# A 4-layer audio tower on 8 cores: high parts of the mixture's hidden layer copied by ScalarE, constant products in late waits of TensorE, new step tables

### What does this kernel compute?

```python
h = _L0_tok_ref(x, ...)                       # signs, 3-tap conv, batch norm: 510 x 64
h = h + _L0_attn_ref(_layernorm(h), ...)      # 8 heads of softmax attention
h = h + _L0_ffn_ref(_layernorm(h), ...)       # "first mixture", below
h = h + _L1_attn_ref(_layernorm(h), ...)      # causal, relu in place of softmax
h = h + _L1_ffn_ref(_layernorm(h), ...)       # 6 experts of three layers, top 2

def _L0_ffn_ref(x, W1, b1, Wg, bg, Wd, bd):   # HID = 256, E = 8
    H = jax.nn.gelu(xf @ W1 + b1, approximate=False)
    probs = jax.nn.softmax((H @ Wg + bg) / TEMP, axis=-1)
    assign = jnp.argmax(probs, axis=-1)
    for e in range(Wd.shape[0]):
        y = H @ Wd[e] + bd[e]
        sel = (assign == e)[:, None]
        out = out + jnp.where(sel, probs[:, e:e + 1] * y, 0.0)
```

### What was edited?

Four things change. DVE's first operation on `hid`, the scaled f16 copy `hid_hi`, becomes an ACT step of its own, `hid_high`, that writes both blocks after both gelus; DVE keeps the subtraction for `hid_lo`. TensorE's table gets `warm@2.7`, `warm@2.3` and `warm@2.13` between late steps of sequences 0 and 1, and the early `warm` steps get other lengths and places. The step `gelu_table`, a one-element gelu that has its function table loaded, moves from the end of ACT's table to a place ahead of `hid@3.0`. The rest of all five tables is in a new order.

```diff
--- before.py
+++ after.py
 
 PE_STEPS = """
-warm@0.54 spread_bn@0.0 xq@0.0 turn_heads@0.0 conv@0.0 warm@0.8 xq@1.0 warm@0.3 turn_head_peaks@0.0 warm@0.21
-spread_heads@0.0 conv@1.0 warm@0.31 xt1@0.0 warm@0.23 z@0.0 warm@0.10 z@0.1 z@0.2 z@0.3 max@0.0 max@0.1 warm@1.19
-max@0.2 warm@1.13 max@0.3 warm@1.5 turn_wo@0.0 warm@1.5 max@0.4 warm@1.8 shift@0.0 warm@1.15 max@0.5 warm@1.3
-scores@0.0 warm@1.11 max@0.6 warm@1.5 scores@0.1 ctx@0.0 fold_model@0.0 max@0.7 scores@0.2 ctx@0.1 shift@0.1 xt1@1.0
...
-scores@3.14 y@2.1 scores@3.15 ctx@3.12 ctx@3.13 ctx@3.14 ctx@3.15 y@2.2 y@2.3 sums@3.0 vo@3.0 e1@0.0 vo@3.1 e1@0.1
-xt4@1.0 vo@3.2 vo@3.3 e2@0.0 e1@0.2 rh@1.0 e1@1.0 e2@0.2 o@0.0 o@0.1 rl@1.0 xt2@3.0 hid@3.0 xt3@2.0 o@0.2 e1@1.1 o@0.3
-zl@2.0 e1@1.2 gate@3.0 y@3.0 vl@2.0 y@3.1 y@3.2 lg@2.0 y@3.3 e2@1.0 lg@2.1 lg@2.2 e2@1.2 lg@2.3 o@1.0 o@1.1 av@2.0
-xt3@3.0 o@1.2 zl@3.0 vl@3.0 o@1.3 lg@3.0 lg@3.1 lg@3.2 xt4@2.0 lg@3.3 rh@2.0 e1@2.0 e1@2.1 av@3.0 e1@2.2 e2@2.0 rl@2.0
-e2@2.2 o@2.0 xt4@3.0 o@2.1 rh@3.0 e1@3.0 o@2.2 e1@3.1 rl@3.0 o@2.3 e1@3.2 e2@3.0 e2@3.2 ol@3.0 ol@3.1 ol@3.2 osum@3.1
...
+vo@3.0 e1@0.0 e1@0.1 vo@3.1 vo@3.2 vo@3.3 xt4@1.0 e1@0.2 e2@0.0 rh@1.0 e1@1.0 warm@2.7 rl@1.0 warm@2.3 e2@0.2 warm@2.13 o@0.0 xt2@3.0 o@0.1
+hid@3.0 e1@1.1 xt3@2.0 o@0.2 o@0.3 zl@2.0 e1@1.2 vl@2.0 gate@3.0 y@3.0 y@3.1 y@3.2 y@3.3 lg@2.0 e2@1.0 lg@2.1 lg@2.2
+e2@1.2 lg@2.3 o@1.0 o@1.1 av@2.0 xt3@3.0 zl@3.0 o@1.2 vl@3.0 lg@3.0 lg@3.1 o@1.3 lg@3.2 xt4@2.0 lg@3.3 rh@2.0 e1@2.0
+e1@2.1 av@3.0 e1@2.2 e2@2.0 rl@2.0 e2@2.2 o@2.0 xt4@3.0 o@2.1 rh@3.0 o@2.2 rl@3.0 e1@3.0 e1@3.1 e1@3.2 o@2.3 e2@3.0
+e2@3.2 ol@3.0 ol@3.1 ol@3.2 osum@3.1
...
 DVE_STEPS = """
-clear@0.0 signs@0.0 bn_pair@0.0 kernel_signs@0.0 heads_first@0.0 heads_peak@0.0 conv@0.0 moments1@0.0 heads_tops@0.0
...
-vo@3.1 vo@3.2 vo@3.3 moments3@2.0 centre3@2.0 moments2@3.0 centre2@3.0 parts3@2.0 parts2@3.0 o@0.0 o@0.1 rl@1.0
-route@1.0 hid@3.0 o@0.2 zl@2.0 gate@3.0 o@0.3 gate_end@3.0 route_end@1.0 y@3.0 vl@2.0 y@3.1 y@3.2 lg@2.0 y@3.3
...
+vo@3.0 y@2.3 vo@3.1 vo@3.2 vo@3.3 moments3@2.0 moments2@3.0 centre3@2.0 centre2@3.0 parts2@3.0 rl@1.0 o@0.0 o@0.1
+parts3@2.0 route@1.0 hid@3.0 o@0.2 o@0.3 gate@3.0 route_end@1.0 gate_end@3.0 zl@2.0 y@3.0 y@3.1 vl@2.0 y@3.2 y@3.3
...
 ACT_STEPS = """
-bn_rows@0.0 xq@0.0 xq@1.0 xt1@0.0 z@0.0 z_whole@0.0 z@0.1 z@0.2 z_whole@0.1 z_whole@0.2 stack@0.0 z@0.3 z_whole@0.3
...
-exp@3.14 second_exp@0.0 exp@3.15 context@3.3 context_high@3.3 e1@0.0 e1@0.1 e2@0.0 xt4@1.0 e1@0.2 e2@0.1 rh@1.0 e2@0.2
-e1@1.0 xt2@3.0 router_exp@1.0 hid@3.0 xt3@2.0 e1@1.1 zl@2.0 gate_exp@3.0 second_exp@1.0 vl@2.0 e1@1.2 lg@2.0 e2@1.0
-lg@2.1 e2@1.1 lg@2.2 e2@1.2 lg@2.3 xt3@3.0 zl@3.0 vl@3.0 lg@3.0 lg@3.1 xt4@2.0 lg@3.2 lg@3.3 rh@2.0 e1@2.0 e1@2.1
-e1@2.2 e2@2.0 e2@2.1 e2@2.2 router_exp@2.0 xt4@3.0 second_exp@2.0 rh@3.0 e1@3.0 e1@3.1 e1@3.2 router_exp@3.0 e2@3.0
-second_exp@3.0 e2@3.1 e2@3.2 gelu_table@3.0 out@3.1 store_last@3.0
...
+context@1.0 context_high@1.0 shift@1.2 exp@1.7 exp@1.8 context@1.1 xt2@0.0 exp@1.9 hid@0.0 xt1@2.0 hid_high@0.0 z@2.0
...
+xt2@1.0 context@2.1 exp@2.10 hid@1.0 hid_high@1.0 shift@2.3 exp@2.11 z@3.2 z@3.3 z_whole@3.2 gate_exp@1.0 context@2.2
...
+xt2@2.0 lg@1.3 exp@3.11 shift@3.3 hid@2.0 hid_high@2.0 second_exp@0.0 context@3.2 exp@3.12 context_high@3.1
+gate_exp@2.0 exp@3.13 context_high@3.2 exp@3.14 exp@3.15 context@3.3 context_high@3.3 e1@0.0 xt4@1.0 e1@0.1 e2@0.0
+rh@1.0 e2@0.1 e1@0.2 e2@0.2 e1@1.0 router_exp@1.0 xt2@3.0 gelu_table@3.0 hid@3.0 xt3@2.0 hid_high@3.0 e1@1.1
+second_exp@1.0 vl@2.0 gate_exp@3.0 zl@2.0 e1@1.2 lg@2.0 e2@1.0 lg@2.1 e2@1.1 e2@1.2 lg@2.2 lg@2.3 xt3@3.0 zl@3.0
+lg@3.0 vl@3.0 lg@3.1 lg@3.2 xt4@2.0 lg@3.3 rh@2.0 e1@2.0 e1@2.1 e1@2.2 e2@2.0 e2@2.1 router_exp@2.0 e2@2.2 xt4@3.0
...
 POOL_STEPS = """
-signs@1.0 root1@0.0 z_low@0.0 z_low@0.1 z_low@0.2 root1@1.0 signs@2.0 z_low@0.3 consts@0.0 z_low@1.0 z_low@1.1
...
 SP_STEPS = """
-stack@0.0 stack@0.1 stack@0.2 stack@0.3 shift@0.1 shift@0.2 stack@1.0 shift@0.3 sums@0.0 stack@1.1 sums@0.1 shift@1.0
...
@@ -1016,6 +1017,15 @@
                     a.activation(hid[:, m, :], bank("hid", b, m)[:], ACT.Gelu,
                                  bias=b1_c[:, m:m + 1], scale=hid_scale[:, 0:1]).then_inc(hidden_in.sem, 1)
 
+            def hidden_high_part(b, k):
+                if b >= 2:
+
+                    act.wait_ge(experts0_ready.sem, experts0_ready.at(b - 2, NB - 1))
+                for m in range(HB):
+                    act.wait_ge(hidden_in.sem, hidden_in.at(b, m))
+                    a.activation(hid_parts[b % 2][0][:, m, :], hid[:, m, :], ACT.Copy,
+                                 scale=hid_down[:, 0:1]).then_inc(hidden_high.sem, 1)
+
             def gelu_table(b, k):
                 a.activation(table_loader[:, 1:2], id32[:, 0:1], ACT.Gelu)
 
@@ -1093,7 +1103,7 @@
                 act.dma_start(out[b, T - TAIL:T, :], out_sb[b % 2][0:TAIL, NB - 1, :]).then_inc(stored[b % 2].sem, 16)
 
             steps = {"out": out_last, "store_last": store_last, "bn_rows": batch_norm_rows, "xq": x_columns, "xt1": rows1, "xt2": rows2, "xt3": rows3, "xt4": rows4, "z": head, "z_whole": head_whole, "stack": stack_keys,
-                     "shift": shift_out, "exp": exp, "context": context_out, "context_high": context_high, "hid": hidden, "gate_exp": exp_gate,
+                     "shift": shift_out, "exp": exp, "context": context_out, "context_high": context_high, "hid": hidden, "hid_high": hidden_high_part, "gate_exp": exp_gate,
                      "zl": late_high, "vl": values, "lg": logits_high, "gelu_table": gelu_table, "rh": router, "router_exp": exp_router,
                      "second_exp": exp_second, "e1": layer1, "e2": layer2}
 
@@ -1344,8 +1354,6 @@
 
                     dve.wait_ge(experts0_ready.sem, experts0_ready.at(b - 2, NB - 1))
                 for m in range(HB):
-                    dve.wait_ge(hidden_in.sem, hidden_in.at(b, m))
-                    v.tensor_scalar(high[:, m, :], hid[:, m, :], hid_down[:, 0:1], None, ALU.mult).then_inc(hidden_high.sem, 1)
                     dve.wait_ge(hidden_high.sem, hidden_high.at(b, m))
                     v.scalar_tensor_tensor(out=low[:, m, :], in0=hid[:, m, :], scalar=hid_down[:, 0:1], in1=high[:, m, :],
                                            op0=ALU.mult, op1=ALU.subtract).then_inc(hidden_split.sem, 1)
```

More of the change, by code:

```diff
@@ L106 @@
-scores@0.5 max@0.10 ctx@0.4 scores@0.6 max@0.11 ctx@0.5 max@0.12 shift@0.2 z@1.3 xq@2.0 scores@0.7 max@0.13 ctx@0.6
+warm@0.54 xq@0.0 spread_bn@0.0 turn_heads@0.0 conv@0.0 warm@0.8 turn_head_peaks@0.0 warm@0.8 xq@1.0 warm@0.20
+spread_heads@0.0 warm@0.5 conv@1.0 warm@0.18 xt1@0.0 warm@0.23 z@0.0 warm@0.10 z@0.1 z@0.2 z@0.3 max@0.0 max@0.1
+warm@1.5 turn_wo@0.0 warm@1.12 max@0.2 warm@1.13 max@0.3 warm@1.13 max@0.4 warm@1.13 shift@0.0 warm@1.15 max@0.5
+warm@1.3 scores@0.0 warm@1.11 max@0.6 warm@1.5 ctx@0.0 scores@0.1 fold_model@0.0 max@0.7 scores@0.2 xt1@1.0 ctx@0.1
@@ L107 @@
+shift@0.1 max@0.8 scores@0.3 ctx@0.2 z@1.0 turn_weight_peaks@0.0 max@0.9 scores@0.4 spread_weights@0.0 ctx@0.3 z@1.1
+z@1.2 max@0.10 scores@0.5 ctx@0.4 scores@0.6 max@0.11 ctx@0.5 max@0.12 shift@0.2 z@1.3 scores@0.7 max@0.13 ctx@0.6
 scores@0.8 max@0.14 ctx@0.7 max@0.15 scores@0.9 ctx@0.8 shift@0.3 max@1.0 scores@0.10 ctx@0.9 max@1.1 scores@0.11
 ctx@0.10 max@1.2 scores@0.12 ctx@0.11 max@1.3 scores@0.13 ctx@0.12 shift@1.0 max@1.4 scores@0.14 ctx@0.13 max@1.5
-scores@0.15 ctx@0.14 max@1.6 scores@1.0 ctx@0.15 max@1.7 scores@1.1 ctx@1.0 max@1.8 scores@1.2 shift@1.1 sums@0.0
@@ L110 @@
[L110 to L124, removed]
@@ L125 @@
-scores@3.14 y@2.1 scores@3.15 ctx@3.12 ctx@3.13 ctx@3.14 ctx@3.15 y@2.2 y@2.3 sums@3.0 vo@3.0 e1@0.0 vo@3.1 e1@0.1
-xt4@1.0 vo@3.2 vo@3.3 e2@0.0 e1@0.2 rh@1.0 e1@1.0 e2@0.2 o@0.0 o@0.1 rl@1.0 xt2@3.0 hid@3.0 xt3@2.0 o@0.2 e1@1.1 o@0.3
-zl@2.0 e1@1.2 gate@3.0 y@3.0 vl@2.0 y@3.1 y@3.2 lg@2.0 y@3.3 e2@1.0 lg@2.1 lg@2.2 e2@1.2 lg@2.3 o@1.0 o@1.1 av@2.0
-xt3@3.0 o@1.2 zl@3.0 vl@3.0 o@1.3 lg@3.0 lg@3.1 lg@3.2 xt4@2.0 lg@3.3 rh@2.0 e1@2.0 e1@2.1 av@3.0 e1@2.2 e2@2.0 rl@2.0
-e2@2.2 o@2.0 xt4@3.0 o@2.1 rh@3.0 e1@3.0 o@2.2 e1@3.1 rl@3.0 o@2.3 e1@3.2 e2@3.0 e2@3.2 ol@3.0 ol@3.1 ol@3.2 osum@3.1
+scores@0.15 ctx@0.14 max@1.6 scores@1.0 ctx@0.15 xq@2.0 max@1.7 scores@1.1 ctx@1.0 max@1.8 scores@1.2 shift@1.1
@@ new lines @@
+sums@0.0 vo@0.0 vo@0.1 scores@1.3 ctx@1.1 max@1.9 scores@1.4 vo@0.2 vo@0.3 max@1.10 scores@1.5 ctx@1.2 max@1.11
+scores@1.6 ctx@1.3 shift@1.2 conv@2.0 scores@1.7 ctx@1.4 ctx@1.5 ctx@1.6 scores@1.8 ctx@1.7 xt2@0.0 scores@1.9
+max@1.12 hid@0.0 scores@1.10 max@1.13 ctx@1.8 xt1@2.0 ctx@1.9 z@2.0 z@2.1 max@1.14 gate@0.0 xq@3.0 max@1.15 z@2.2
+y@0.0 y@0.1 shift@1.3 y@0.2 z@2.3 scores@1.11 max@2.0 y@0.3 max@2.1 scores@1.12 ctx@1.10 max@2.2 scores@1.13 ctx@1.11
+max@2.3 scores@1.14 ctx@1.12 max@2.4 shift@2.0 scores@1.15 ctx@1.13 max@2.5 ctx@1.14 ctx@1.15 scores@2.0 max@2.6
@@ new lines @@
+xt3@0.0 scores@2.1 max@2.7 ctx@2.0 sums@1.0 vo@1.0 vo@1.1 max@2.8 scores@2.2 shift@2.1 vo@1.2 zl@0.0 vo@1.3 scores@2.3
```

(50 more changed lines are left out.)

37 lines of the change are left out of this document (23 added, 14 removed).

### What did one profiled run look like?

How to read it: one execution, slowest core, us unless ns; L and a number is a source line. 1 busy time by engine, 2 the same in 40 slices (tenths; PEclk the granted TensorE clock), 3 DMA queues, 4 the chain that set the end, 5 groups by cost and what they waited for, 6 DMA issues and landing times.

```text
span 262.3 us, 5708 instructions; the slowest of 8 cores (260.6 to 262.3 us)
## 1 busy us (share of the span) xinstructions
PE 246.3 (94%) x1960; PEld 114.2 (44%) x1960; DVE 216.6 (83%) x564; ACT 167.9 (64%) x250; POOL 154.2 (59%) x278
## 2 busy tenths in 40 slices
...
GB/s 124 221 132 124 120 4 1 60 64 61 63 0 2 2 63 60 46 58 24 0 60 65 1 62 60 2 3 2 3 0 1 4 0 15 2 6 22 1 14 29
DMA packets 12043, 10.41 MB, mean 40 GB/s; under 512 B 4398, under 2 KB 11246, under 8 KB 11886
## 3 DMA queue, kind: packets, MB, share of 16 engines
...
HBM read 3.12 MB, written 0.52 MB: 14 GB/s over the span
## 4 chain that ended last, share of the span: by engine, by line
PE 73%; DVE 17%; ACT 4%; issue 4%; POOL 1%; DVEq 0%; POOLq 0%; ACTq 0%
PE c_bank L1719 21%; PE g_bank L1526 20%; PE s_bank L1703 11%; PE m_bank L1526 10%; PE s_bank L1551 2%; PE c_bank L1551 2%; DVE shift L1307 2%; PE s_bank L1526 2%; DVE part_sum L1336 2%; ACT probs L985 1%; DVE ln_stats L1237 1%; DVE ln_parts L1272 1%; ACT xt L912 1%; DVE ln_parts L1271 1%; DVE xn L1268 1%
## 5 line engine op out<-in xcount | busy, mean ns | idle before, releaser
L985 ACT ACTIVATE probs<-s_bank,exp_scale 128x1024 f32<-128x1024 f32 x64 | 71.4, 1115 | 29.3 <-PE s_bank L1703 26.9
L1307 DVE TENSOR_REDUCE shift<-m_bank 128x2 f16<-128x1020 f32 x60 | 73.2, 1220 | 17.8 <-PE m_bank L1526 17.1
L1719 PE MATMUL c_bank<-probs,xn 128*64 128x512 f32 (+1 forms) x256 | 66.2, 612 | 0.2
L852 POOL TENSOR_TENSOR z_all<-z_whole,z_all 128x512 f16<-128x512 f32 x16 | 18.6, 1167 | 25.7 <-ACT z_whole L950 25.6
L834 POOL TENSOR_TENSOR ln_r<-ln_var,minus_half 128x4 f32<-128x4 f32 x16 | 17.1, 1071 | 19.8 <-DVE ln_var L1242 19.8
L807 POOL TENSOR_TENSOR context_lo<-context,context_hi 128x512 f16<-128x512 f32 x16 | 18.5, 1159 | 14.1 <-ACT context_hi L1005 14.1
L1719 PEld LDWEIGHTS c_bank<-probs,xn 128*64 128x64 f32 (+1 forms) x256 | 13.9, 135 | 26.0 <-issue 24.2
L1703 PE MATMUL s_bank<-q_both,k_twice 64*128 64x512 f16 x128 | 24.8, 383 | 0.3 <-ACT probs L985 0.2
L1703 PE MATMUL s_bank<-q_shift,k_one 64*128 64x512 f16 x128 | 24.3, 376 | 0.0
L1526 PE MATMUL m_bank<-k_twice,q_both 64*128 64x510 f16 x112 | 21.6, 383 | 1.8 <-DVE shift L1307 1.8
L1526 PEld LDWEIGHTS m_bank<-k_twice,q_both 64*128 64x128 f16 x112 | 5.4, 93 | 25.0 <-DVE shift L1307 15.7
...
## 6 DMA issues: line engine op xcount, KB each, us to landing
...
```

The lines of the kernel that those rows point to most:

```text
L852: g.tensor_tensor(z_all[:, k, 1, :], z_whole[k % 2][:], z_all[:, k, 0, :], ALU.subtract).then_inc(heads_lo_in.sem, 1)
L985: a.activation(probs[m % PROBS][:], s_pair[:], ACT.Exp, scale=exp_scale[:, of:of + 1]).then_inc(probs_ready.sem, 1)
L1307: v.tensor_reduce(to, max_banks(b, m)[:, :, 0:T], axis=AX, op=ALU.max, negate=True).then_inc(max_ready.sem, 1)
L1719: last = t_.matmul(c_bank[s * D:(s + 1) * D, :], xn1[b % 2][0:keys, j, :], probs[q % PROBS][0:keys, s, :], start=j == 0, stop=j == NB - 1, ...
```

### How long did it take before?

| | before |
|---|---|
| median of 3 runs (lowest to highest) | 263.8 us (262.78 to 264.07) |
| the profiled execution's own time | 264.05 us |
| its span on the slowest core (core 7) | 262.3 us |
| spans of the cores | 260.6 to 262.3 us |
| PE busy | 246.3 us (94%) |
| DVE busy | 216.6 us (83%) |
| ACT busy | 167.9 us (64%) |
| POOL busy | 154.2 us (59%) |
| chain that ended last | PE 73%, DVE 17%, ACT 4%, issue 4% |

### What did the forecast say?

TensorE was taken to bound the kernel up to about 195 us, the latency of dependent layers behind that. Gains of 1.0 (clock), 0.6 (gelu table), 0.5 (f16 copies) and 0.4 us (order) sum to -2.5 us: 261.3 us, between 259.0 and 264.0.

### Faster or slower?

The edit cost 0.87% of the run time.

The changed kernel took 266.13 us (median of 6 runs, 265.78 to 266.49), the kernel before 263.91 us in the same comparison. The ratio is 1.0087, with a 95% interval of 1.0072 to 1.0103: slower by 2.2 us.

A forecast was written before the change was run, and what follows sets the result against it.

The forecast's parts named there:

- TensorE bounds the kernel up to 195 us: Up to about 195 us: TensorE is full, so freed DVE time buys nothing unless the new order needs fewer waits.
- The order of the tables: New order of the engines' steps: a gain of 0.4 us, an estimate for which the rows give no price.
- The prediction's own case for a slower end: Full middle part: constant products, ACT's copies or bank order add a microsecond's wait per sequence, 265.3 us; slower by over 0.5%: 0.10.
- The clock: Late waits: constant products fill them against slow spells costing up to 1.6 us of the slowest core; gain 1.0 us.
- Gelu's table: Ahead of the late gelu: loading the table earlier takes its 1.28 us off that path; half counted, 0.6 us.
- The f16 copies off VectorE: Hidden layer: eight copies of 0.48 us leave DVE, the four of sequences 2 and 3 late; gain 0.5 us.

### Why was the prediction wrong?

The main cause of the 2.2 us is the late bias rows of the first mixture, and it was shown from both sides. The new GpSimd table puts the inverse root for the layer norm of sequence 2 ahead of the split of the bias rows into bf16 parts. GpSimd idles 2.58 us for a variance from VectorE, the split ends at 85.04 us in place of 81.39 us, and TensorE stands 1.6 us in front of its first product with the rows. With that one pair of steps put back, the changed kernel took 264.34 us (ratio 1.0019, 1.0009 to 1.0029) in place of 266.13 us. With the same pair swapped in the kernel before, that kernel became slower by a ratio of 1.0035 (1.002 to 1.005). Only the stage around 90 us moved, which is measured from the 25th to the 29th of ScalarE's 64 exponentials: by 1.58 us in the mean of the cores in the one kernel, by 1.63 us in the other. In the changed kernel the larger part of it is the clock. On the three cores of the changed kernel whose clock held, the stage took 19.9 us, and with the split put back 19.2 us: 0.65 us are the longer wait itself, since 0.9 us of waiting for the hidden layer's low part stay. On the other five the clock fell behind the wait and cost another 1.2 to 1.6 us each, 0.9 us in the mean. In the kernel before with the pair swapped, where the wait was 1.0 to 1.1 us, the clock fell there on one core only, and most of the 1.63 us is the wait.

The forecast was 261.3 us, with a range of 259.0 to 264.0 us; 266.13 us lies outside, on the other side. Its steps, one by one:

- **TensorE bounds the kernel up to 195 us, so the change can act only behind that.** The first half was right (busy for 84.88 us of 85.00 between 110 and 195 us), the second did not follow. Where an engine is full, freed time elsewhere wins nothing, but any new wait of that engine is paid in full. The change touches all tables, so it could act there by adding waits, and it did: the stage around 90 us became 2.56 us longer, and up to the last exponential TensorE stood still for another 1.23 us in place of 0.72 us. This is the step that failed.
- **The order of the tables as a gain of 0.4 us.** That was the term mis-sized, and with the wrong sign. It was an estimate without a row behind it; what the moved steps of GpSimd wait for, and who waits for their results, has no part in it. The late rows alone are a loss of 1.6 us in the mean of the cores. The prediction's own case for a slower end spoke of new waits of TensorE in the full part, one microsecond for each sequence, and put them down to banks and to products that stand in the way. Of the kind it was right, of the cause not; that its 265.3 us came near the measured 266.13 us is luck, as no such row of four waits is there.
- **The clock, a gain of 1.0 us.** The mechanism was right in the tail. Without the 23 constant products three of eight cores fell to the lower clock behind 211 us and took 70.0 us from the last exponential to the end, the others 68.5 to 68.7 us. That is 1.4 us on such a core and 0.6 us in the mean. The size of 1.6 us for the spread of the cores was too large as a reading of before: core 7 also started its first exponential 0.87 us later than core 3 (26.72 and 25.85 us), which the tail has nothing to do with; from the last exponential to the end it took 0.6 us longer (70.7 and 70.1 us). In the mean of its cores the kernel before lost only 0.2 us there (five cores at 70.0 to 70.1 us, three at 70.5 to 70.7 us), so 1.0 us was not to be won, only about 0.6 us on the slowest core. And the clock that was saved there was lost elsewhere: behind the 1.6 us wait for the rows it fell on five of eight cores.
- **Gelu's table, a gain of 0.6 us.** The number was right: with the step put back at the end the tail grew by 0.6 us, from 68.56 to 69.17 us. The reason for taking half of the load's 1.28 us was not. It was taken because VectorE, nearly full, would hide the rest; the trace shows that ScalarE itself, busy with a copy until 214.32 us, let the load start only 0.74 us and the first gelu 0.61 us earlier, and that this came through to the end whole. So the match of the size is in part luck. The Trainium skill, page "ScalarE: Activation LUTs", section "What ACT_TABLE_LOAD costs", gives about 1283 ns for the load and about 1380 ns for a drain with each switch. The load agrees with the trace's 1.28 us; the drain is not seen as idle time here, since the load began at 214.33 us, right behind a copy that ran from 213.72 us for 0.60 us, and the next operation at 215.63 us, 0.02 us after the load; a switch cost ScalarE about 1.3 us here.
- **The f16 copies off VectorE, a gain of 0.5 us.** The tail agrees in size: with the copies back on VectorE it grew by 0.7 us. But the working counted the four copies of sequences 2 and 3 as late, and only two of them are: in the kernel before, those of sequence 2 started at 183.4 and 184.6 us, ahead of the last scores, and those of sequence 3 at 215.3 and 216.5 us. And the effect was not in the tail alone. With the split put back, moving the copies to VectorE cost 3.1 us in the mean of the cores between the 29th and the last exponential, where TensorE waited 1.78 us for the low part of sequence 1 and the clock fell on seven of eight cores. So in these tables the copies on ScalarE are worth far more than their 0.48 us each; in the tables of before it was not tried. VectorE's busy time fell from 216.6 to 211.7 us.

What stays open: with the split put back the kernel is still slower than before, by a ratio of 1.0019. By the stages it loses 1.0 us around 90 us, about 0.55 us in the middle once a context product that changed sides is taken off, and wins about 0.8 us in the tail. The middle's loss goes with the longer waits of TensorE named above; which moved steps bring them was not tested. Around 90 us TensorE still waits 0.9 us for the hidden layer's low part. In the kernel before, it transposed the signs of sequence 3 ahead of that product (four products, 0.49 us), and now it does so behind it; whether this uncovers the wait was not tested. With the copies on VectorE too that stage was only 0.27 us shorter (18.96 against 19.23 us), so about that part belongs to the copies. The three gains of the tail, each by taking it away alone, are 0.6 us (the constant products), 0.6 us (gelu's table) and 0.7 us (the copies); the tail as a whole gained only 0.8 us. A part of the difference is that the constant products guard against a loss that the kernel before had only in small part. Whether the new order of the tail takes the rest back was not isolated.

On the clock, the Trainium skill, page "TensorE: Matmul & The Clock Gate", section "Part 1: The HAM clock gate (the "warmup" mystery)", says that the gate sets the clock by how busy the array has been recently. This trace agrees in kind: the falls at 91 us came behind the wait for the rows, those behind 211 us behind shorter waits of the tail, and with constant products in these the clock stayed up (1.00 from 211 to 217 us on core 7, against 0.83 and 0.60 in the two halves without them).
